# Macaron layer: q and k produced by column, the dense steps moved to other places in the plan

**Profile.** One profiled execution on the slowest core, in us unless ns is written; L12 is line 12 of the kernel. 1 busy time (PEld: TensorE's weight loads), 2 busy tenths in 40 slices (PEclk: granted clock), 3 DMA queues, 4 the chain that ended last, 5 costly groups with the idle time before them and its releaser, 6 DMA issues. The chain is left out here.

```text
span 1112.3 us, 18629 instructions
## 1 busy us (share of the span) xinstructions
PE 1029.6 (93%) x6415; PEld 491.3 (44%) x6415; DVE 896.0 (81%) x1869; ACT 712.4 (64%) x1351; POOL 527.2 (47%) x574
## 2 busy tenths in 40 slices
PE   7778989999999999999999999999999999989887
PEld 5334334444445444444444444444444444334334
DVE  4567879888888889898888889888888888888523
ACT  2102767667676767677676767677676767676761
POOL 6444455637282745647381845547282815320200
PEclk9866999999999999999999999999999999999998
DMA  2110202020211102020211102020201011020000
GB/s 65 34 45 1 58 19 59 18 56 17 56 27 41 42 19 59 15 55 18 56 27 49 34 25 58 12 55 27 56 18 52 21 31 42 18 56 11 3 10 9
DMA packets 27325, 38.14 MB, mean 34 GB/s; under 512 B 8096, under 2 KB 9760, under 8 KB 27232
## 3 DMA queue, kind: packets, MB, share of 16 engines
q1 hardware_dynamic: 26656, 36.17, 12.6%
q10 hardware_dynamic: 576, 0.79, 0.3%
HBM read 5.34 MB, written 4.19 MB: 9 GB/s over the span
## 5 line engine op out<-in xcount | busy, mean ns | idle before, releaser
L566 DVE TENSOR_REDUCE neg_max<-max_ps 128x1 f32<-128x512 f32 x1024 | 668.0, 682 | 131.4 <-PE max_ps L721 128.4
L495 ACT ACTIVATE probs<-exp_ps 128x512 f32<-128x512 f32 x1000 | 543.6, 597 | 185.4 <-PE exp_ps L709 183.1
L721 PE MATMUL max_ps<-k_op,q_op 32*128 32x512 f32 x1024 | 326.4, 505 | 9.6 <-DVE neg_max L566 8.7
L709 PE MATMUL exp_ps<-q_op,k_op 32*128 32x512 f32 x1000 | 310.3, 496 | 15.4 <-ACT probs L495 15.3
L737 PE MATMUL pv_ps<-probs,v_aug 128*32 128x512 f32 x2048 | 272.9, 605 | 3.5 <-ACT probs L495 3.5
L709 PEld LDWEIGHTS exp_ps<-q_op,k_op 32*128 32x128 f32 x1000 | 123.8, 182 | 247.2 <-ACT probs L495 177.6
L442 POOL TENSOR_SCALAR var_eps<-mean_var 128x4 f32<-128x4 f32 x48 | 11.7, 243 | 284.1 <-DVE mean_var L630 284.1
L721 PEld LDWEIGHTS max_ps<-k_op,q_op 32*128 32x128 f32 x1024 | 129.8, 184 | 29.2 <-DVE neg_max L566 24.2
L767 PE MATMUL dense_ps<-w_downT,hid 128*128 128x128 f32 x768 | 102.5, 285 | 6.1 <-DVE hid L609 4.5
L767 PEld LDWEIGHTS dense_ps<-w_downT,hid 128*128 128x128 f32 x768 | 91.6, 194 | 21.5 <-issue 15.8
L534 ACT ACTIVATE tanh<-dense_ps 128x512 f32<-128x512 f32 x96 | 57.7, 601 | 62.7 <-PE dense_ps L760 60.9
(11 more groups left out here) (123 smaller groups left out, 1157.8 us busy)
## 6 DMA issues: line engine op xcount, KB each, us to landing
q_op<-q_hi SPq DMA_DIRECT2D x128, 64.0 KB
k_op<-k_hi SPq DMA_DIRECT2D x120, 64.0 KB
x_in<-L_attn_x SPq DMA_DIRECT2D x16, 256.0 KB, 2.7
q_op<-q_lo SPq DMA_DIRECT2D x64, 64.0 KB
out<-y_out SPq DMA_DIRECT2D x16, 256.0 KB, 2.0
k_op<-k_lo SPq DMA_DIRECT2D x60, 64.0 KB
q_op<-zeros SPq DMA_DIRECT2D x64, 16.0 KB
q_op<-max_rows SPq DMA_DIRECT2D x64, 16.0 KB
```

Of the source, the lines that this page charges most:

```text
L495: nc.scalar.activation(probs[:, t, hs, :], exp_bank(n)[:], ACT.Exp).then_inc(exp_done, 1)
L566: nc.vector.tensor_reduce(neg_max[x // PAIR_TILES][:, t, 4 * half + hs:4 * half + hs + 1], max_ps[m % N_MAX][:], AX_X, ALU.max, negate=Tru ...
L709: nc.tensor.matmul(exp_bank(n)[:], operand["k"][b % 2][head_strip(hs), g, tile(t)], operand["q"][b % 2][head_strip(hs), g, :], start=True, ...
L721: nc.tensor.matmul(max_ps[m % N_MAX][:], operand["q"][b % 2][head_strip(hs), g, tile(t)], operand["k"][b % 2][head_strip(hs), g, :], start ...
```

**Timings so far.**

| | before |
|---|---|
| time, median of 3 runs | 1112.93 us (1111.11 to 1115.59) |
| time of the profiled execution | 1114.19 us |
| span of the profiled execution | 1112.3 us |
| TensorE (PE) busy | 1029.6 us, 93% |
| VectorE (DVE) busy | 896.0 us, 81% |
| ScalarE (ACT) busy | 712.4 us, 64% |
| GpSimd (POOL) busy | 527.2 us, 47% |
| mean granted TensorE clock | 0.969 of full speed |

**Reference program.**

```python
qkv = x @ qkv_w.T + qkv_b                       # x: layernorm, (16, 512, 128)
q, k, v = (qkv[0], qkv[1], qkv[2])              # 16 heads of 8
q = apply_rotary(q, cos, sin)                   # q * cos + (pairs swapped, one negated) * sin
k = apply_rotary(k, cos, sin)
attn = softmax(q k^T * scale); out = (attn v) @ proj_w.T + proj_b

x = x + 0.5 * ffn(layernorm(x))                 # ffn: down(silu(gate(x)) * up(x)), hidden 384
x = x + attention(layernorm(x))
x = x + 0.5 * ffn(layernorm(x))
```

**Patch.** q and k come out of TensorE already transposed: one matmul with the weight as the stationary operand gives 128 channels by 512 positions (`kT`, `qT`), ScalarE adds the bias per partition while it copies, two DMAs write the rows swapped in pairs (`swapK`, `swapQ`), and rope is three operations of 128x512 for each of q and k, on tables of cosine and sine that are widened and transposed once at the start. The transposes of the rotated q and k are gone; v stays four matmuls by row, in one bank. The first two up sums of the first FFN and all three of the second are split: their third matmul (`upEnd`) stands one step later, behind the PV of that step. The dense work moves: norm1, the first FFN, qkv earlier, v's bias later, the first oT from step 22 to 35, and the second FFN's down from steps 55 and 57 to 65 and 79. hid and x_attn have two buffers each, oT one for each half; the shift of the second sequence (`SECOND`) is 14 steps and not 9; fewer matmuls that only keep TensorE busy (`WARM`) stand before the first sequence's qkv.

```diff
 WHEN = [
-    ("gate1", 0, -69), ("up1", 0, -69), ("silu1", 0, -68.5), ("hid1", 0, -68),
-    ("gate1", 1, -67), ("up1", 1, -67), ("silu1", 1, -66.5), ("hid1", 1, -66),
-    ("gate1", 2, -66), ("up1", 2, -65), ("silu1", 2, -65), ("hid1", 2, -64.5),
-    ("down1", 0, -63), ("down1", 1, -63), ("ffn1", 0, -62.5), ("down1", 2, -61), ("down1", 3, -61), ("ffn1", 1, -60.5),
...
-    ("xT2", 0, -54), ("qkv", 0, -53), ("qkv", 1, -53), ("qkv", 2, -51), ("qkv", 3, -49),
-    ("rope", 0, -47), ("rope", 1, -46), ("rope", 2, -45), ("rope", 3, -43),
-    ("kT", 0, -40), ("kSplit", 0, -40), ("qT", 0, -38), ("qSplit", 0, -38),
...
+    ("gate1", 0, -73), ("up1", 0, -73), ("upEnd1", 0, -72), ("silu1", 0, -72.5), ("hid1", 0, -72),
+    ("gate1", 1, -71), ("up1", 1, -71), ("upEnd1", 1, -70), ("silu1", 1, -70.5), ("hid1", 1, -70),
+    ("gate1", 2, -69), ("up1", 2, -69), ("silu1", 2, -68.5), ("hid1", 2, -68),
+    ("down1", 0, -67), ("down1", 1, -67), ("ffn1", 0, -66.5), ("down1", 2, -65), ("down1", 3, -65), ("ffn1", 1, -64.5),
...
+    ("xT2", 0, -59), ("kT", 0, -55), ("qT", 0, -55), ("swapK", 0, -54), ("swapQ", 0, -53), ("v", 0, -53),
+    ("ropeK", 0, -49), ("ropeK", 1, -48), ("ropeK", 2, -47), ("kSplit", 0, -46),
+    ("ropeQ", 0, -45), ("ropeQ", 1, -45), ("ropeQ", 2, -44), ("qSplit", 0, -43),
...
-    ("oCopy", 0, 16), ("oT", 0, 22), ("oDiv", 0, 22.5),
-    ("oCopy", 1, 32), ("oT", 1, 34), ("oDiv", 1, 34.5),
+    ("oCopy", 0, 16), ("oCopy", 1, 32), ("oT", 0, 35), ("oDiv", 0, 35.5), ("oT", 1, 35), ("oDiv", 1, 36),
...
-    ("gate2", 2, 52), ("up2", 2, 53), ("silu2", 2, 53), ("hid2", 2, 53.5),
-    ("down2", 0, 55), ("down2", 1, 55), ("ffn2", 0, 55.5), ("down2", 2, 57), ("down2", 3, 57), ("ffn2", 1, 57.5), ("store", 0, 58),
+    ("gate2", 2, 53), ("up2", 2, 53), ("upEnd2", 2, 54), ("silu2", 2, 53.5), ("hid2", 2, 54),
+    ("down2", 0, 65), ("down2", 1, 65), ("ffn2", 0, 65.5), ("down2", 2, 79), ("down2", 3, 79), ("ffn2", 1, 79.5), ("store", 0, 80),
...
-WARM = {("gate1", 0, 0): 2, ("xT2", 0, 0): 6, ("kT", 0, 0): 5, ("xT3", B - 1, 0): 6, ("gate2", B - 1, 0): 2}
+WARM = {("gate1", 0, 0): 2, ("xT2", 0, 0): 3, ("xT3", B - 1, 0): 6, ("gate2", B - 1, 0): 2}
...
+                ns.tensor_tensor(whole[k][:], plain[k][:], cosT[:], ALU.mult).then_inc(rope_part[k], 1)
...
+                ns.tensor_tensor(swapped[k][:], swapped[k][:], sinT[:], ALU.mult).then_inc(rope_part[k], 1)
...
+                ns.tensor_tensor(whole[k][:], whole[k][:], swapped[k][:], ALU.add).then_inc(rope_part[k], 1)
...
+                elif what in ("swapK", "swapQ"):
...
+                    for e in range(2):
+                        sp.dma_start(swapped[k][e:P:2, :], plain[k][1 - e:P:2, :]).then_inc(plain_swapped[k], 16)
...
+                    nc.scalar.activation(plain[k][:], dense_ps[bank(st)][:], ACT.Identity,
+                                         bias=b_col[:, "qk".index(k):"qk".index(k) + 1]).then_inc(dense_read[bank(st)], 1)
...
                 elif what in ("kT", "qT"):
-                    pe.wait_ge(rot_ready, b + 1)
+                    if what == "kT":
+                        wait_read(pe, ("xT2", b, 0))
                     at = 0 if what == "qT" else C
-                    transposes(st, lambda t: rot_a[:, t, at:at + C])
+                    nc.tensor.matmul(dense_ps[k][:], w_qkvT[:, at:at + C], xT_2[:],
+                                     start=True, stop=True).then_inc(dense_ready, 1)
...
+                elif what.startswith("upEnd"):
+                    n = {"1": "1", "2": "3"}[what[-1]]
+                    nc.tensor.matmul(dense_ps[bank(("up" + what[-1], b, x))][:], w_lo["up"][:, tile(x)], hi[n][:],
+                                     start=False, stop=True).then_inc(dense_ready, 1)
...
-                elif what == "qkv":
-                    if x == 0:
-                        wait_read(pe, ("xT2", b, 0))
-                    nc.tensor.matmul(dense_ps[k][:, 0:3 * C], xT_2[:, tile(x)], w_qkvT[:],
-                                     start=True, stop=True).then_inc(dense_ready, 1)
+                elif what == "v":
+                    for t in range(T):
+                        ins = nc.tensor.matmul(dense_ps[k][:, tile(t)], xT_2[:, tile(t)], w_qkvT[:, 2 * C:3 * C],
+                                               start=True, stop=True)
+                    ins.then_inc(dense_ready, 1)
```

More of the change, by code:

```diff
@@ L60 @@
     ("xT3", 0, 45), ("split3", 0, 45),
[4 rows of a table removed]
[4 rows of a table added]
 ] + [("pv", 4 * g + t, 8 * g + 2 * t + 2) for g in range(GROUPS) for t in range(T)]
-SECOND = {"xT2": 9, "qkv": 9, "rope": 9, "kT": 9, "kSplit": 9, "qT": 9, "qSplit": 9, "vAug": 9, "place": 5}
-ON_DVE = {("norm1", 0), ("split1", 0), ("norm2", 0), ("rope", 0), ("kSplit", 0), ("qSplit", 0),
+SECOND = {"xT2": 14, "kT": 14, "swapK": 14, "qT": 14, "swapQ": 14, "v": 14, "ropeK": 14, "kSplit": 14, "ropeQ": 14, "qSplit": 14,
+          "place": 5}
+LATE_END = {(f"up{what[-1]}", x) for what, x, when in WHEN if what.startswith("upEnd")}
+ON_DVE = {("norm1", 0), ("split1", 0), ("norm2", 0), ("ropeK", 0), ("kSplit", 0), ("ropeQ", 0), ("qSplit", 0),
           ("norm3", B - 1), ("split3", B - 1)}
@@ L98 @@
 PLAN = plan()
-WARM = {("gate1", 0, 0): 2, ("xT2", 0, 0): 6, ("kT", 0, 0): 5, ("xT3", B - 1, 0): 6, ("gate2", B - 1, 0): 2}
-DENSE_USERS = ("maxT", "oT", "xT1", "xT2", "xT3", "kT", "qT", "attnT", "proj", "down1", "down2", "qkv",
+WARM = {("gate1", 0, 0): 2, ("xT2", 0, 0): 3, ("xT3", B - 1, 0): 6, ("gate2", B - 1, 0): 2}
+DENSE_USERS = ("maxT", "oT", "xT1", "xT2", "xT3", "kT", "qT", "attnT", "proj", "down1", "down2", "v",
                "gate1", "gate2", "up1", "up2")
@@ L114, in number_uses @@
             use[st] = len(use)
-        if what in DENSE_USERS and not (what.startswith("down") and x % 2 == 0):
+        if what.startswith("upEnd"):
+            done[("up" + what[-1], b, x)] = len(done)
+        elif what in DENSE_USERS and not (what.startswith("down") and x % 2 == 0) and (what, x) not in LATE_END:
             done[(what, b, x - 1) if what.startswith("down") else st] = len(done)
@@ L148, in macaron_layer @@
         rows_qkv = probs[:, 3, 0, :]
+        wide = [probs[:, 0, k, :] for k in range(2)]
+        cosT = sb("cosT", [P, L])
+        sinT = sb("sinT", [P, L])
         w_hi = {k: sb(f"w_{k}_hi", [P, HID], F32R) for k in ("gate", "up")}
@@ L153, in macaron_layer @@
         w_projT = sb("w_projT", [P, C])
-        b_qkv = sb("b_qkv", [P, 3 * C])
+        b_v = sb("b_v", [P, C])
+        b_col = sb("b_col", [P, 2])
         b_proj = sb("b_proj", [P, C])
@@ L160, in macaron_layer @@
         x_res = [sb(f"x_res{k}", [P, T, C]) for k in range(N_RES)]
-        x_attn = sb("x_attn", [P, T, C])
+        x_attn = [sb(f"x_attn{k}", [P, T, C]) for k in range(2)]
         y_out = sb("y_out", [P, T, C])
@@ L174, in macaron_layer @@
         silu = [sb(f"silu{k}", [P, L]) for k in range(2)]
[L175 to L178, removed]
+        hid = {n: sb(f"hid{n}", [P, J, L]) for n in "12"}
+        plain = {k: sb(f"{k}_plain", [P, L]) for k in "kq"}
+        swapped = {k: sb(f"{k}_swapped", [P, L]) for k in "kq"}
+        v_rows = [sb(f"v_rows{k}", [P, T, C]) for k in range(2)]
         operand = {k: [sb(f"{k}_op{n}", [P, GROUPS, L], F32R) for n in range(2)] for k in "qk"}
@@ L185, in macaron_layer @@
         max_rows = [sb(f"max_rows{k}", [16, L], F32R) for k in range(2)]
-        oT = sb("oT", [P, L])
+        oT = [sb(f"oT{k}", [P, L]) for k in range(2)]
         recip = sb("recip", [P, T, 4, 2])
@@ L219, in macaron_layer @@
         res_ready = sem("res_ready")
-        rope_part = sem("rope_part")
-        rot_ready = sem("rot_ready")
+        tables_wide = sem("tables_wide")
+        tables_T = sem("tables_T")
+        tables_ready = sem("tables_ready")
+        plain_swapped = {k: sem(f"plain_swapped_{k}") for k in "kq"}
+        rope_part = {k: sem(f"rope_part_{k}") for k in "kq"}
         placed = [sem(f"placed{g}") for g in range(GROUPS)]
@@ L290, in normalize @@
             n = int(what[-1]) - 1
-            src = (x_in[b % 2], x_ffn1, x_attn)[n]
+            src = (x_in[b % 2], x_ffn1, x_attn[b % 2])[n]
             if b >= 1:
@@ L304, in split @@
             k = what[-1] if what in ("split1", "split3") else what[0]
-            wait_read(eng, (f"xT{k}" if k in "13" else f"{k}T", b, 0))
-            if k in "kq":
+            if k in "13":
+                wait_read(eng, (f"xT{k}", b, 0))
+            else:
+                eng.wait_ge(rope_part[k], 3 * (b + 1))
                 for g in range(GROUPS):
@@ L316, in rope @@
             what, b, x = st
[L317 to L320, removed]
+            k = what[-1].lower()
             if x == 0:
                 if b == 0:
[L323 to L327, removed]
-            elif x == 1:
[L329 to L340, removed]
-            else:
-                eng.wait_ge(rope_part, 4 * b + 4)
-                ns.tensor_tensor(rot_a[:], rot_a[:], rot_b[:], ALU.add).then_inc(rot_ready, 1)
```

(104 more changed lines are left out.)

8 lines of the change are left out of this document (2 added, 6 removed), and 10 rows, old and new, of the table WHEN.

**Predicted.** TensorE, busy 63.8 of 66 us, was taken to set the pace: 1113 - 19 (transposes) - 10 (even packing) + 3 (tail) = 1087 us, range 1070 to 1105.

**Effect.** Change in run time: +1.6%.

The changed kernel takes 1131.24 us (median; the kernel before 1112.16 us beside it): 1.0157 times the time of before, 95% interval 1.0118 to 1.0196. It is slower by 1.6%; 1087 us had been forecast.

A forecast was written before the change was run, and what follows sets the result against it.

The forecast's parts named there:

- The gain of 10 us from TensorE's idle time, by even packing: Dense work moved between steps wins a third of TensorE's 2.1 us idle per sequence, 0.7 x 15 = 10 us.
- The transposes as the gain: Eight rope transposes leave TensorE: 1.25 us per sequence, 19 us over about 15 sequences.
- The prices of the matmuls themselves: q, k and v on TensorE per sequence afterwards: 1.16 + 2 x 1.06 = 3.3 us.
- TensorE as the engine that sets the pace: In the steady part TensorE, busy 63.8 of 66 us, sets the pace; ScalarE's exponentials wait for its scores.
- The way to the other side that was named: hid waits for up sums ending behind a PV, holding VectorE: 2 us in each of 15 sequences, 1124 us; slower 0.09.
- Nothing net at the start: At the start of the run, where the clock is 0.66, the change gains and loses nothing net.
- +3 us in the tail: After the last sequence, late down2 and the later oT delay some work into the tail: +3 us.

**Why the prediction was wrong.**

**Main cause of the outcome.** The new plan made two waits of TensorE that happen in every sequence. The transposes of attn waited 1.35 us for VectorE, because the division of the first half had moved from step 22 to right ahead of that of the second half. gate1 waited 0.95 to 2.6 us for GpSimd, because the split of the first FFN's input, 4 steps ahead of gate1 where it had been 18, had come to stand behind the split of k, which itself waited 4.07 us for DMAs, and behind two rope steps. With the first division back at step 22 the kernel took 1118.8 us and not 1131.2; with the split five steps earlier 1111.3; with both 1104.5, 0.65% below the 1112 of the kernel before (ratio 0.9935, 0.9915 to 0.9954). The two waits cost some 25 us, more than the whole loss.

**The gain of 10 us from TensorE's idle time, by even packing.** This is the step that turned the sign. The forecast let the new places win a third of the 2.2 us in 66 in which TensorE was idle; the idle time in the middle rose to 4.05 us. The third was taken from TensorE's busy share alone, and the forecast did not ask whether the operands of a moved matmul would be there: a moved matmul is ready only after VectorE's or GpSimd's work, whose places in their own queues moved too. With both waits taken out, the new plan takes 1104.5 us and the old plan with q and k by column 1103.1: no gain of the new places as a whole can be seen. In the middle they do win 0.4 us per sequence then (61.2 against 61.6 us), but in the traces the start takes it back: the first exponential comes 4.9 us later, and the first two sequences take 4.9 us more.

**The transposes as the gain: 1.25 us per sequence, 19 us.** The mechanism was right, the size was not. With only q and k by column, in the plan of before, the kernel took 1103.1 us: 0.6 us per sequence (62.2 to 61.6) and 9 us in all. TensorE was freed for 1.17 us, but half of that stood in place of a wait: without the transposes the second score matmul of the step starts 0.29 us behind the first, when ScalarE has emptied its bank. The prices of the matmuls themselves were right: q, k and v cost 3.1 us per sequence, and 3.3 had been forecast.

**TensorE as the engine that sets the pace, since it is busy 63.8 of 66 us.** Only in part. With VectorE's reduction cut from 682 to 419 ns, by taking the row maximum over half of the keys, and no matmul changed, a sequence fell from 62.2 to 60.0 us. The busy time of matmuls covers waits: the records of the score matmuls last 0.5 us and overlap, so that a delay of 0.3 us between two of them shows no idle time. The Trainium skill says it, in Trainium Kernel Development and Optimization, Performance Expectations: matmul busy time is a bad measure of how close a kernel is to its limit, because matmuls are pipelined. This case's trace agrees: 97% busy, and yet 2.2 of 62.2 us were VectorE's to give.

**The way to the other side that was named: VectorE held up at hid, 2 us in each sequence, because the up sum ends behind a PV.** That is not what happened. In the whole run of the changed kernel VectorE stood 3.3 us for the ends of up sums:

```profile
L637 DVE TENSOR_TENSOR hid<-silu,dense_ps 128x512 f32<-128x512 f32 x96 | 65.1, 678 | 4.5 <-PE dense_ps L790 3.3
```

Between 200 and 920 us TensorE waited 3.8 us at gate or up and 3.0 us at down for hid, 0.6 us per sequence in all (1.5 us in all before), while a wait of up to 0.4 us for silu, twice per sequence before, went away. So it is by luck that the 1124 us of this rival lie near the measured 1131.

**Nothing net at the start, +3 us in the tail.** The tail was +3.0 us (33.0 after the last exponential, 30.0 before), as forecast; there is some luck in that, since with one or both of the waits taken out it was 31.3 to 32.6 us. The start was not neutral: the first exponential came 1.4 us later, and the first two sequences took 4.1 us more. The split five steps earlier, alone or with the other move, brought the first sequence from 67.1 to 63.2 or 63.1 us (60.2 before). All four traces of the new places have the clock at half for 17 to 20 us from 109 to 114 us on, early in the first sequence, and none of the four of the old places has it at half behind 111 us there. In 20 us of it TensorE did 76 matmuls, where it did 130 before (the two plans have other matmuls there, so not all of this is the clock). What brings this stretch about was not tried.

**What was not in the forecast at all: the clock in the middle and at the end.** Behind some of the two waits the granted clock fell to half for about 3.4 us (at 154, 342, 496 and 990 us), and from 1001 us for 10 us behind no wait above 0.4 us, where before it stayed full from 111 to 1056 us. One short drop cost 1.2 us. With both waits gone none was left in the middle of the run.

**Why the two moves don't add.** At full clock each alone brought a sequence from 62.2 to near 61.2 us, and so did both. The steps show it: with the first division at step 22, that step and the next, in which gate1 and up1 stand, take 5.25 to 5.27 us together wherever the split stands; with the split moved alone they take 3.78. With both moves up1 waits there 0.53 us for the bank that the division reads.

**What stays open.** Another place for the first division, away from gate1 and up1 and from the second division, was not tried, nor a start without the stretch at half clock.

**What to carry to other kernels.**

When in-order queues share one plan, moving work to fill one engine's gaps moves its producers too: for each moved consumer, read off the other engines' queues when its operand will be ready, and what stands ahead of it there (here a split that came 4 steps ahead of its user and not 18, behind one that waited 4 us for DMAs). Take a TensorE busy share of 97% as no proof that TensorE sets the pace: look at the distances between starts of matmuls, and ask of each piece of work removed whether the wait behind it would have been there anyway. When two repairs don't add, compare the lengths of the steps: here one took back in a step what the other had won in it. The gain of one sound part (here 9 us) can be had alone; test the parts of a combined change one by one.

**What the runs showed of the hardware.**

The granted clock of TensorE fell from 1.00 to 0.50 of full speed (2.4 to 1.2 GHz) behind single waits in a stretch in which it was otherwise busy nearly all the time (61.95 of 66 us between 388 and 454 us): behind one of 2.34 us at 340.7 and behind one of only 1.35 us at 495.6, while most waits of 1.35 us, at the same place of other sequences, had no such effect. The Trainium skill, in TensorE: Matmul & The Clock Gate, What's actually happening, tells of a gate that lets through part of the clock's pulses by how busy the array has been of late. These rows agree with it in kind, and do not show why one wait of 1.35 us was followed by a drop and another was not.
